# Set-up by products, moved weight splits, earlier row loads and a different turn count in a graph-convolution and feed-forward kernel

**Trace summary.** How to read it: one execution, slowest core, us unless ns; L and a number is a source line. 1 busy time by engine, 2 the same in 40 slices (tenths; PEclk the granted TensorE clock), 3 DMA queues, 4 the chain that set the end, 5 groups by cost and what they waited for, 6 DMA issues and landing times.

```text
span 3247.9 us, 77739 instructions
## 1 busy us (share of the span) xinstructions
PE 3030.4 (93%) x23566; PEld 2924.7 (90%) x23567; DVE 2546.9 (78%) x8136; ACT 1715.5 (53%) x3532; POOL 2084.3 (64%) x2361
## 2 busy tenths in 40 slices
PE   1899999999988999999999952999999999999998
PEld 0899999999988999999999951999999899999997
DVE  5888888888857999999999976777776677676765
ACT  1888888888875666666666630222222222222322
POOL 3666666666626655665666612778887787787774
PEclk9999999999999999999999975999999999999999
DMA  4677777777747888888888840121221222222110
GB/s 116 178 191 195 196 191 192 195 195 190 195 131 207 239 235 236 237 240 239 236 235 239 238 121 11 40 47 39 41 49 40 43 48 51 49 45 48 44 38 15
DMA packets 471240, 447.75 MB, mean 138 GB/s; under 512 B 171777, under 2 KB 426246, under 8 KB 471185
## 3 DMA queue, kind: packets, MB, share of 16 engines
q1 hardware_dynamic: 342721, 259.26, 28.4%
q0 software_dynamic: 126064, 184.75, 23.6%
q10 hardware_dynamic: 2400, 3.15, 0.3%
HBM read 318.02 MB, written 130.78 MB: 138 GB/s over the span
## 4 chain that ended last, share of the span: by engine, by line
PE 77%; POOL 9%; issue 7%; DVE 4%; DMA 2%; ACT 0%; SPq 0%; POOLq 0%; DVEq 0%; ACTq 0%
PE ps L1304 15%; PE ps L1302 15%; PE ps L1303 15%; PE ps L1316 14%; PE ps L1309 6%; POOL sb_X L389 3%; PE ps L1459 3%; PE ps L1458 3%; PE ps L1460 3%; POOL sb_SG L389 2%; POOL result L469 2%; PE ps L1324 2%; POOL rest_rows L476 1%; DVE sb_G L951 1%; DVE sb_U L1044 0%
## 5 line engine op out<-in xcount | busy, mean ns | idle before, releaser
L673 DVE TENSOR_TENSOR sb_U<-ps,sb_U 128x500 fp32r<-128x500 f32 x800 | 502.3, 669 | 212.6 <-ACT sb_U L1117 211.7
L389 POOL DMA_INDIRECT sb_G<-in_x,sb_idx x500 | 522.9, 1046 | 175.3 <-issue 175.3
L389 POOL DMA_INDIRECT sb_G<-hidden,sb_idx x500 | 519.2, 1038 | 176.2 <-issue 176.2
L1117 ACT ACTIVATE sb_U<-ps 128x500 fp32r<-128x500 f32 x800 | 437.7, 587 | 281.4 <-PE ps L1316 209.4
L1316 PE MATMUL ps<-sb_S,sb_G 128*128 128x100 f32 x4000 | 481.4, 276 | 33.0 <-ACT sb_G L1136 24.8
L1269 ACT ACTIVATE sb_GL<-ps,sb_fb_col 128x500 f32<-128x500 f32 x416 | 282.2, 678 | 431.6 <-PE ps L1460 403.7
L1316 PEld LDWEIGHTS ps<-sb_S,sb_G 128*128 128x128 f32 x4000 | 468.8, 194 | 34.2 <-issue 17.7
L1302 PE MATMUL ps<-sb_f_hi,sb_U 128*125 128x256 f32 x1664 | 471.4, 283 | 1.4 <-DVE sb_U L1046 1.2
L1303 PE MATMUL ps<-sb_f_lo,sb_U 128*125 128x256 f32 x1664 | 467.4, 281 | 0.0
L1304 PE MATMUL ps<-sb_f_hi,sb_U 128*125 128x256 f32 x1664 | 466.7, 280 | 0.0
L1262 ACT ACTIVATE sb_CTH<-ps 128x500 fp32r<-128x500 f32 x106 | 56.6, 586 | 543.8 <-PE ps L1309 543.8
(11 more groups left out here) (278 smaller groups left out, 8591.7 us busy)
## 6 DMA issues: line engine op xcount, KB each, us to landing
sb_X<-in_x SPq DMA_DIRECT2D x200, 448.0 KB
hidden<-sb_O SPq DMA_DIRECT2D x100, 448.0 KB
sb_X<-hidden SPq DMA_DIRECT2D x100, 448.0 KB
result<-sb_O SPq DMA_DIRECT2D x100, 448.0 KB
sb_X<-in_x SPq DMA_DIRECT2D x200, 52.0 KB
sb_edge_tab<-edge_records SPq DMA_DIRECT2D x500, 2.0 KB
sb_G<-in_x,sb_idx POOLq DMA_INDIRECT x500
sb_G<-hidden,sb_idx POOLq DMA_INDIRECT x500
```

What stands on the lines that cost most here:

```text
L389: gp.indirect_dma_start(out=out_t[:, j], out_offset=None, in_=table, in_offset=bass.IndirectOffsetOnAxis(ap=offsets[:, j:j + 1], axis=0), ...
L673: v.tensor_tensor(lo[:, s, d, :], banks[bank][:, 0:GN], hi[:, s, d, :].bitcast(fp32), ALU.subtract).then_inc(e["lo"], 1)
L1117: s_.activation((XTH if own else ATH)[:, s, d, :], banks[bank][:, 0:GN], ACT.Copy).then_inc(e["hi"], 1)
```

**Starting point.**

| what | value |
|---|---|
| time, median of 3 runs | 3252.78 us (3251.59 to 3253.72) |
| profiled execution, own time | 3249.62 us |
| profiled execution, span | 3247.9 us |
| TensorE busy | 3030.4 us (93%) |
| VectorE, ScalarE, GpSimd busy | 2546.9, 1715.5, 2084.3 us |
| matmuls of L1458 in the third stage | 832, 16 in a turn |
| split of a feed-forward weight | 1.91 us on ScalarE (L1166), 2.29 us on VectorE (L537) |

**Computes.**

```python
def mean_agg(x, src, tgt):                 # sums of the source rows of each node over its edge count
    return segment_sum(x[src], tgt) / maximum(segment_sum(1, tgt), 1)
def conv(x, W_l, b, W_r):
    return mean_agg(x, src, dst) @ W_l + b + x @ W_r
ln = layernorm(x)
x = x + conv(relu(conv(ln, W1_l, b1, W1_r)), W2_l, b2, W2_r)
z = layernorm(x)
w = z @ wr + br                            # router weight of each row
sel = top_k(w, N // 2)[:N // 2 - 1]        # 24999 rows
x[sel] += (gelu(z[sel] @ w1 + b1) @ w2 + b2) * w[sel]
```

**Change tried.**

- The neighbours' indices, the ends of runs, the carries and the tile starts no longer go through DRAM: TensorE transposes or shifts them by a product with the identity, and VectorE copies them out of PSUM.
- In the set-up the edge records come ahead of the weight splits and the bias rows. The split of the first feed-forward weight moves into the first four groups of the first convolution, that of the second into its last four.
- The rows of the first two groups of the second convolution are loaded while the first ends, and GpSimd copies their source indices before the hidden rows are stored.
- A lane has 188 columns for its rows in place of 200, and the number of turns is 3 + 2 x pairs with 47 turns for the lanes' own columns. For these inputs the third stage makes 51 turns in place of 52. The last turn prepares no next one.
- Ahead of the first group of each stage TensorE makes 24, 40 or 16 transposes of a constant, whose result nothing reads.

```diff
-    MAIN_OCTS = -(-KSEL // (R * OCT))
-    MAIN = MAIN_OCTS * OCT
+    MAIN_TURNS = -(-KSEL // (R * TN)) - 3
+    MAIN = MAIN_TURNS * TN
+    MAIN_OCTS = -(-MAIN // OCT)
+    REST_PAIR = (MAIN_TURNS - 3) // 2
+    assert MAIN_TURNS % 2 == 1 and REST_PAIR == MAIN_OCTS - 2
     REST_OCTS = -(-(KSEL // NC + 1) * (NC - MAIN) // (R * OCT))
-    OVER_OCTS = 5
+    OVER_OCTS = 6
     OVER = OVER_OCTS * OCT
...
-            sp.wait_ge(q["cleared"], 2)
-            sp.dma_start(near_i[1:R, 0:1], dst_blk[0:R - 1, EB - 1:EB]).then_inc(q["near_in"], 16)
-            sp.dma_start(near_i[0:R - 1, 1:2], dst_blk[1:R, 0:1]).then_inc(q["near_in"], 16)
-            sp.dma_start(blk_last_i[:, :], dst_blk[:, EB - 1:EB].rearrange("p a -> a p")).then_inc(q["near_in"], 16)
-            sp.wait_ge(q["ends"], 1)
-            sp.dma_start(ends_dram.rearrange("c p -> p c"), run_end[:, :]).then_inc(q["dram_out"], 16)
-            sp.wait_ge(q["dram_out"], 16)
-            sp.dma_start(run_row[:, :, :], ends_dram[None, :, :]).then_inc(q["ends_in"], 16)
-            sp.wait_ge(q["carries"], 1)
-            sp.dma_start(carry_dram[None, :, :], carry_row[:, :, :]).then_inc(q["dram_out"], 16)
-            sp.wait_ge(q["dram_out"], 32)
-            sp.dma_start(carry_in[:, :], carry_dram.rearrange("c p -> p c")).then_inc(q["carry_ld"], 16)
-            sp.wait_ge(q["tables"], 1)
-            sp.dma_start(rec[0:E, :].rearrange("(p j) w -> p j w", p=R), stat[:, :, :]).then_inc(q["rec_out"], 16)
+            sp.wait_ge(q["rest_set"], 1)
             sp.dma_start(rec[E:E + EC, :], pad_rec[:, :]).then_inc(q["rec_out"], 16)
-            sp.wait_ge(q["cleared"], 1)
             sp.dma_start(rest_dram.rearrange("(p a) w -> p (a w)", p=R),
                          no_row[:, 0:2 * (REST_OCTS + 1) * OCT]).then_inc(q["rest_out"], 16)
-            sp.wait_ge(q["tables"], 2)
-            sp.dma_start(lo_dram.rearrange("(p k) -> p k", k=TN), lo_i[:, :]).then_inc(q["dram_out"], 16)
-            sp.wait_ge(q["dram_out"], 48)
-            sp.dma_start(lo_row[:, :], lo_dram[None, :]).then_inc(q["lo_in"], 16)
+            sp.wait_ge(q["rec_done"], 1)
+            sp.dma_start(rec[0:E, :].rearrange("(p j) w -> p j w", p=R), stat[:, :, :]).then_inc(q["rec_out"], 16)
             sp.wait_ge(q["rest_out"], 16)
             sp.wait_ge(q["rec_out"], 32)
-            sp.wait_ge(q["lo_in"], 16)
+            sp.wait_ge(q["lo_row"], 1)
...
-            for g in range(NG - 4, NG + 3):
+            for g in range(NG - 4, NG - 2):
                 store_h(g - 3, (g - 3) % 2)
             for s in range(2):
+                sp.wait_ge(a[f"st{s}"], 32)
+            for g in range(2):
+                sp.wait_ge(a["T"], KD * (NG - 3 + g))
+                load_rows(sp, X[0:R, g], rows_of(x, g), b[f"x{g}"])
+            store_h(NG - 5, 1)
+            store_h(NG - 4, 0)
+            for g in range(2):
+                sp.wait_ge(a["T"], KD * (NG - 1 + g))
+                load_rows(sp, XN[0:R, g], rows_of(h_dram, g), b[f"h{g}"])
+            for g in range(NG - 3, NG):
+                store_h(g, g % 2)
+            sp.wait_ge(q["fix_ok"], 1)
+            num_a = sp.value_load(fix_num[0:1, 0:1], min_val=0, max_val=NG)
+            for s in range(2):
...
                 with sp.If(num > 0):
+                    if not second:
+                        for s in range(2):
+                            sp.wait_ge(b[f"x{s}"], 32)
+                            sp.wait_ge(b[f"h{s}"], 32)
...
+                    if not second:
+                        for g in range(2):
+                            load_rows(sp, X[0:R, g], rows_of(x, g), q["again"])
+                            load_rows(sp, XN[0:R, g], rows_of(h_dram, g), q["again"])
+                        sp.wait_ge(q["again"], 4 * 32)
...
-            for g in range(2):
-                load_h(g, g, True)
-                load_xb(g, g, True)
...
+            for s in range(2):
+                pool.wait_ge(a[f"ga{2 + s}"], 16 * TE * (NG // 4))
+                edge_sources(s, 2 + s, b["idx"])
             repair(fa, False)
             for s in range(2):
                 pool.wait_ge(a[f"st{s}"], 32 * (NG // 2))
...
             def gather_h(g, s, first):
                 if not first:
                     pool.wait_ge(b["A"], 2 * g - 2)
-                edge_sources(g, s, b["idx"])
-                fetch(GB[:, s], h_dram, idx[:, s], b[f"ga{s}"])
+                    edge_sources(g, 2 + s, b["idx"])
+                fetch(GB[:, s], h_dram, idx[:, 2 + s], b[f"ga{s}"])
...
-            with pool.Fori(2 * OVER_OCTS, MAIN_OCTS - 2) as i:
+            with pool.Fori(2 * OVER_OCTS, REST_PAIR) as i:
                 pair(i)
-            last = MAIN_OCTS - 2
-            fetch_selected(2 * last + 3, 1, MAIN_OCTS)
-            store_selected(2 * last, 0)
-            fetch_selected(2 * last + 4, 0, 1, False, True)
-            store_selected(2 * last + 1, 1)
-            with pool.Fori(MAIN_OCTS, octs) as i:
-                fetch_selected(2 * i + 1, 1, i + (1 - MAIN_OCTS), False, True)
-                store_selected(2 * i - 2, 0)
-                fetch_selected(2 * i + 2, 0, i + (2 - MAIN_OCTS), False, True)
-                store_selected(2 * i - 1, 1)
+            with pool.Fori(REST_PAIR, pairs) as i:
+                fetch_selected(2 * i + 3, 1, i + (1 - REST_PAIR), False, True)
+                store_selected(2 * i, 0)
+                fetch_selected(2 * i + 4, 0, i + (1 - REST_PAIR), False, True)
+                store_selected(2 * i + 1, 1)
+            for n in range(3):
+                store_selected(2 * pairs + n, n % 2)
             for s in range(2):
-                store_selected(2 * last_oct + s, s)
-            for s in range(2):
-                pool.wait_ge(c[f"sc{s}"], 16 * TN * octs)
+                pool.wait_ge(c[f"sc{s}"], 16 * TN * (pairs + (2 - s)))
...
-            v.tensor_copy(dst_f, dst_i)
-            dve.wait_ge(q["near_in"], 48)
-            v.tensor_copy(blk_last[:, :], blk_last_i[:, :]).then_inc(q["blk_last_ok"], 1)
-            after(v.tensor_copy(near[:, :], near_i[:, :]), st)
+            after(v.tensor_copy(dst_f, dst_i), st)
+            dve.wait_ge(q["pool_const"], 2)
+            v.tensor_scalar(blk_diag[:, :], ident[0:R, 0:R], dst_f[:, EB - 1:EB], None, ALU.mult)
+            after(v.tensor_scalar(blk_ends[:, :], dst_f[:, 0:EB:EB - 1], 1.0, None, ALU.add), q["blk_last_ok"])
             v.tensor_tensor(goes_on[:, 1:EB], dst_f[:, 1:EB], dst_f[:, 0:EB - 1], ALU.is_equal)
+            v.tensor_tensor(wgb[0][:, 1:EB], dst_f[:, 0:EB - 1], dst_f[:, 1:EB], ALU.is_le)
+            dve.wait_ge(q["turned"], 1)
+            after(v.tensor_scalar(near[:, :], banks[1][0:R, 0:2], -1.0, None, ALU.add), st)
...
-            v.tensor_tensor(wgb[0][:, 1:EB], dst_f[:, 0:EB - 1], dst_f[:, 1:EB], ALU.is_le)
             after(v.tensor_tensor(wgb[0][:, 0:1], near[:, 0:1], dst_f[:, 0:1], ALU.is_le), st)
...
+            dve.wait_ge(q["turned"], 2)
             for k in range(TN):
...
-            weight_low(0)
-            dve.wait_ge(q["ends_in"], 16)
+            dve.wait_ge(q["turned"], 3)
+            v.tensor_copy(run_row[:, 4, :], banks[3][0:1, 0:R])
+            after(v.tensor_copy(run_row[:, 0:4, :].rearrange("a n p -> a (n p)"), banks[2][0:1, 0:4 * R]), st)
...
+            dve.wait_ge(q["turned"], 4)
+            after(v.tensor_copy(carry_in[:, :], banks[4][0:R, 0:2]), st)
+            v.tensor_tensor_scan(from_start, before, one, carry_in[:, 0:1], ALU.mult, ALU.add)
+            after(v.tensor_tensor_scan(to_end[:, ::-1], behind[:, ::-1], one, carry_in[:, 1:2], ALU.mult, ALU.add), st)
+            after(v.scalar_tensor_tensor(deg, from_start, -1.0, to_end, ALU.add, ALU.add), st)
+            v.reciprocal(stat[:, :, 2], deg)
+            v.tensor_copy(stat[:, :, 1], dst_f)
+            v.memset(stat[:, :, 3], 0.0)
+            dve.wait_ge(q["src_in"], 16)
+            after(v.tensor_copy(stat[:, :, 0].bitcast(i32), src_i), q["rec_done"])
             dve.wait_ge(q["bias_ld"], 16 * 6)
-            v.tensor_copy(ones_r[:, :], ones[:, :])
...
-            for n in range(1, len(convs)):
+            for n in range(len(convs)):
                 weight_low(n)
...
-            after(v.scalar_tensor_tensor(lo_f[:, :], blk_f[:, :], float(EB), blk_cnt[:, :], ALU.mult, ALU.add), st)
-            after(v.tensor_copy(lo_i[:, :], lo_f[:, :]), q["tables"])
-            weight_low(len(convs))
-            dve.wait_ge(q["lo_in"], 16)
+            after(v.scalar_tensor_tensor(lo_f[:, :], blk_f[:, :], float(EB), blk_cnt[:, :], ALU.mult, ALU.add), q["lo_done"])
+            dve.wait_ge(q["turned"], 5)
+            by_tile = "a (p k) -> a k p"
+            after(v.tensor_copy(lo_row[:, :].rearrange(by_tile, k=TN),
+                                banks[5][0:1, 0:NT].rearrange("a (k p) -> a k p", k=TN)), q["lo_row"])
+            dve.wait_ge(q["bias_ld"], 16 * 6)
+            v.tensor_copy(ones_r[:, :], ones[:, :])
...
```

(181 more changed lines are left out.)

10 lines of the change are left out of this document (2 added, 8 removed).

**Estimate beforehand.** TensorE was taken to bound nearly all of the run, idle only in the set-up and at two stage changes. Terms -19 - 7 - 2.5 - 23 - 1.5 + 2 = -51 us gave 3202 us, range 3190 to 3214.

**Outcome.** Run time went down by 1.4%.

The changed kernel takes 3206.53 us (3204.53 to 3207.96, 4 runs) against 3253.25 us (3251.59 to 3255.27) for the kernel before: ratio 0.9856, 95% interval 0.9839 to 0.9873, 46.7 us less. The profiled executions span 3202.8 and 3247.9 us, 45.1 apart.

A forecast was written before the change was run, and what follows sets the result against it.

The forecast's parts named there:

- a gain of 2 us that did not come: Between the convolutions: first 20 neighbour products, 4.60 us against 2.45 one group later, get 2 us shorter with transposes ahead.
- a cost of 2 us that did not show: First convolution: two weight splits moved into it, where TensorE has no idle time, add 2 us.
- One turn for 23.1 us and 1.5 us at the end: Third stage: 51 turns for 52 save 23 us; a last turn without the next one's transposes and normalizing saves about 1.5.
- The set-up: Before the first convolution: TensorE products and VectorE copies replace chained transfers, with bias and weight work behind the records; 19 us less.
- the neighbours: Set-up: replacing the neighbour and last-edge loads, 7.57 us, by products and copies saves about 4.5 us.
- the run ends: Set-up: replacing their transfer out and back, 6.83 + 2.62 us, by products and copies saves about 7 us.
- the tile starts: Set-up: replacing their transfer out and back, 8.12 + 1.87 us, by products and copies saves about 7.5 us.
- The first hidden gather: Between the convolutions: with 2 MB of row loads taken away early it lands in 2.84 us for 7.70, 5 us less.
- The whole change between the convolutions: Between the convolutions: 7 us less, 5 from the first hidden gather and 2 from the neighbour products.
- Transposes of a constant: Ahead of a stage's first group they fill TensorE: 2 us less between the convolutions, 2 to 3 in the third stage.
- The two weight splits in the first convolution: Each takes 2.29 us on VectorE and 1.91 on ScalarE where TensorE has no idle time; 2 us more.

**Why the prediction was right.**

3202 us were forecast, in a range of 3190 to 3214; 3206.5 were measured. The sum held because its two large terms did. The main cause of the 46.7 us is one turn less in the third stage with a trimmed last turn (23.5 us in the traces) and a shorter set-up (19.3 us). The change between the convolutions gives 5.3 us and the first two turns of the third stage 3.3; 6.6 us go back into a longer list and 0.7 into the first convolution. With 1.0 us between the second group of the second convolution and the third stage, which is left unexplained, this makes the 45.1 us between the two profiled executions. Part of the agreement is luck: a gain of 2 us that did not come and a cost of 2 us that did not show, both below, cancel.

- One turn for 23.1 us and 1.5 us at the end, forecast 24.5: the traces give 23.5, the turn 23.03 and the end only 0.5. With the third stage's part alone the kernel took 3233.5 us against 3250.0.
- The set-up, forecast 19 us less, gave 19.3, and its three steps came close to the forecast: 4.9 us for the neighbours (4.5 forecast), 6.3 for the run ends (7) and 7.2 for the tile starts (7.5), although what replaces a transfer, put at 2 to 2.5 us without a row, takes 1.2 to 3.3.
- The forecast gave all of the set-up's 19 us to the transfers through DRAM, and that was wrong in one term, the tile starts. With the transfers put back and the new order of the set-up kept (the edge records ahead of the weight splits), 14.5 of the 19.3 us returned: 5.0 for the neighbours, 6.4 for the run ends, 1.9 for the carries, which the forecast put at nothing, and only 1.1 for the tile starts. Their transfer took 10 us in the kernel before, issued 2.8 us after the store of the edge records on the same queue; with the new order, where the records and the list's blank rows are stored earlier and no feed-forward weight is loaded beside it, the same transfer takes 3.8 us. Which of these held it was not tried. So the new order by itself gives 6.2 us at the tile starts; it gives 4.8 in all, mainly because the carries' transfer, which bias and weight work covered in the kernel before, lies open with it. The sum did not depend on which of the two gave the 6.2 us.
- The first hidden gather, forecast 5 us earlier because 2 MB of row loads leave its way: with these loads put back late it landed after 8.21 us, with them early after 3.75, and the stage change is 4.7 us shorter. The whole change between the convolutions gave 5.3 us where 7 were forecast.
- Transposes of a constant, forecast to give 2 us at the stage change and 2 to 3 in the third stage: the first is wrong. TensorE was idle for 3 us between its transposes and the landing of the gather, and the neighbour products then took 4.06 us, against 4.60 without the filling and 2.45 one group later; the second group started no earlier for it. In the third stage, where real transposes follow at once, the first two turns became 3.3 us shorter.
- The two weight splits in the first convolution, forecast to cost 2 us, cost nothing that shows. From its second group to its last activations the first convolution took 874.2 us in the changed kernel and 873.5 in the kernel before, but 874.1 in the kernel before with the third stage's part of the change alone, which has no split there, and 873.0 in the changed kernel with the second convolution's first rows loaded late, which has both.
- The step that was missing is what the lower number of columns brings for GpSimd: 48 scatters of rows that are over in place of 40. While it makes four a pair of turns, GpSimd needs 49.3 us for a pair and TensorE 46.1. The 34.7 us by which its gathers lead shrink to 8 by the 22nd turn, and from there TensorE waits about 2 us in each turn until the list is done: in seven turns of the changed kernel, in three to four before. With the same 48 scatters at three a pair the kernel took 3197.2 us against 3250.0 for the kernel before, the 48 middle turns were 8.3 us shorter than in the changed kernel, and TensorE waited for no gather in them. With this term of 6.6 us the sum would have come to about 3208 us.

**What to carry to other kernels.**

Price a helper engine by its period over the stretch in which it has extra work, not by its busy share: GpSimd showed 80% busy while it was 7% too slow (49.3 us a pair for 46.1), since the 0.3 us of issue before each of its DMAs does not count as busy, and its lead hid this for twenty turns. A transfer that the chain names is worth what it takes behind the traffic that is left, so put one back alone before its whole duration is booked to its removal. Work that fills TensorE paid where real work followed at once (3.3 us in two turns); ahead of a wait of 3 us it gave 0.5 us, which the next group did not keep.

**What was not expected of the hardware.**

TensorE's granted clock fell after an idle time when the work had already begun. At the change of stage 40 transposes of a constant and 8 real ones kept TensorE busy for 7.3 us, in which the granted clock rose from 0.51 (950 to 955 us) to 1.00, from the lower to the higher of its two levels (1.2 and 2.4 GHz). It stayed at 1.00 through 2.98 us of idle time, was 0.87 in the first microsecond with neighbour products and 0.50 in the next three: they took 4.06 us against 2.45 one group later. After 1.51 us of idle time, in the kernel with three scatters a pair, whose convolutions are the same, they took 2.48 us, and after 7.89 us, with the first rows loaded late, 4.61. In the third stage 16 transposes in 3.6 us and 8 real ones at once behind them ran at 0.50; from the first products on the clock was 1.00, and matmuls took 0.39 us in place of 0.62. The Trainium skill, TensorE: Matmul & The Clock Gate, Part 1, says that "the default state is throttled, and activity releases the throttle"; the rise in both places and the fall behind the idle time agree with it.

A GpSimd indirect scatter of 8 bytes a row occupies it for 1.20 us (median of 48), as one of 1 KB a row does (1.21 us, median of 204), so eight more of them cost GpSimd as much time as eight row stores. The Trainium skill, DMA: Bandwidth & Descriptors, section SWDGE vs HWDGE vs iDMA, says that GpSimd computes the descriptors of its DMAs in software; a time that does not depend on the bytes agrees with it.
